# Adjacency chunks and later weights loaded one after the other, each on the landing of the one in front

### Which function is being tuned?

```python
# x: (8, 1024, 64), adj: (1024, 1024) of zeros and ones
h = relu(layernorm(x));  x = x + layer0(h, H, adj, W, ...)      # first layer
h = relu(layernorm(x));  x = x + layer1(h, adj, W1, b1, W2, b2) # three steps of adj @ v
h = relu(layernorm(x));  x = x + layer2(h, adj, Wh, W_out, ...) # attention over the graph
h = relu(layernorm(x));  x = x + layer3(h, adj, W)              # adj @ h, normalised by degrees

def layer0(x, H, adj, ...):
    h = x @ W
    alpha = softmax(where(H.T > 0, leaky_relu(h @ a_node), NEG))
    agg = alpha @ h                                       # one row for each of 64 hyperedges
    ...
    deg = maximum(adj.sum(-1), 1)
    industry = (adj / deg) @ (x @ W_ind)
    ...
```

### Which lines change?

Behind the issue of each chunk of the adjacency, SyncE waits until that chunk has landed. So chunk 1 is issued when chunk 0 is there, and so on, and w1 when chunk 3 is there. x and both parts of w0 are issued as before, and chunk 0 right behind them. The waits for the chunks at the end go, since they have been passed by then.

```diff
                 for i in range(T // CHUNK):
                     s = slice(i * CHUNK, (i + 1) * CHUNK)
                     eng.dma_start(adjT[:, s, :], adj_t[:, s, :]).then_inc(adj_in[i], 16)
+                    eng.wait_ge(adj_in[i], 16)
                 eng.dma_start(w1_s[:, :], w1).then_inc(w1_in, 16)
-                for s in (x_in, w0a_in, w0_in, w1_in, *adj_in):
+                for s in (x_in, w0a_in, w0_in, w1_in):
                     eng.wait_ge(s, 16)
```

### What did one profiled run look like?

One profiled execution on the slowest core, in us unless ns is written; L12 is line 12 of the kernel. 1 busy time (PEld: TensorE's weight loads), 2 busy tenths in 40 slices (PEclk: granted clock), 3 DMA queues, 4 the chain that ended last, 5 costly groups with the idle time before them and its releaser, 6 DMA issues.

```text
span 229.3 us, 6660 instructions; the slowest of 8 cores (227.3 to 229.3 us)
## 1 busy us (share of the span) xinstructions
PE 211.7 (92%) x2425; PEld 153.9 (67%) x2425; DVE 167.1 (73%) x431; ACT 116.6 (51%) x316; POOL 33.2 (14%) x64
## 2 busy tenths in 40 slices
PE   7979999899988999999999998899899987999891
PEld 7867755577877666767498887677665544678650
DVE  3575597877946998868995686988776678757551
ACT  2531136135436771513644589999965546574300
POOL 6240044858700300000000000000000000000000
PEclk9998999999999999999999999999999999999998
DMA  5999300000000297000000000000039900000001
GB/s 155 287 333 342 143 3 4 6 0 3 0 0 1 49 183 140 0 3 4 1 6 0 3 3 0 3 3 3 0 117 277 340 3 3 0 3 0 0 4 54
DMA packets 2197, 14.21 MB, mean 62 GB/s; under 512 B 240, under 2 KB 496, under 8 KB 880
## 3 DMA queue, kind: packets, MB, share of 16 engines
q1 hardware_dynamic: 2016, 11.64, 15.7%
q0 software_dynamic: 144, 2.10, 5.2%
HBM read 15.57 MB, written 0.26 MB: 69 GB/s over the span
## 4 chain that ended last, share of the span: by engine, by line
PE 68%; DVE 13%; issue 8%; DMA 4%; ACT 3%; POOL 1%; DVEq 1%; SPq 0%; ACTq 0%; POOLq 0%
PE ps L1122 9%; PE ps L1437 5%; PE ps L675 5%; PE ps L1800 4%; PE ps L1848 4%; DMA w_s<-w 4%; PE ps L1898 3%; PE ps L1464 3%; PE ps L1338 3%; PE ps L1837 3%; PE ps L1481 2%; DVE picks L2014 2%; PE ps L1828 2%; PE ps L179 2%; PE ps L1494 2%
## 5 line engine op out<-in xcount | busy, mean ns | idle before, releaser
L1579 ACT ACTIVATE adjM<-ps,nmax 128x128 f32<-128x128 f32 x64 | 22.7, 384 | 2.1 <-DVE nmax L1664 2.1
L1122 PE MATMUL ps<-adjT,hn 128*64 128x256 f32 x192 | 21.8, 382 | 0.0
L179 PE MATMUL ps<-ones 128*128 128x128 f32 x116 | 19.6, 321 | 1.6 <-POOL ones L468 1.6
L179 PEld LDWEIGHTS ps<-ones 128*128 128x128 f32 x116 | 17.6, 230 | 4.6 <-issue 4.5
L1122 PEld LDWEIGHTS ps<-adjT,hn 128*64 128x64 f32 x192 | 13.3, 137 | 7.4 <-issue 1.0
L1579 ACT ACTIVATION_READ_ACCUMULATOR adjM<-ps,nmax 128x1 f32 x64 | 14.4, 225 | 0.0
L504 POOL TENSOR_TENSOR dd<-dd,beta 128x640 f32<-128x640 f32 x8 | 10.9, 1370 | 21.1 <-DVE beta L957 14.5
L1356 DVE SCALAR_TENSOR_TENSOR picks<-picks 128x512 f32<-128x512 f32 x16 | 10.3, 687 | 3.9 <-PE ps L1800 3.9
L1481 PE MATMUL ps<-ident,adjM 128*128 128x128 f32 x64 | 9.8, 278 | 3.4 <-DVE adjM L1672 3.3
L1348 ACT ACTIVATE picks<-ps,w_s 128x512 f32<-128x512 f32 x16 | 10.1, 685 | 5.4 <-PE ps L1338 5.4
L1664 DVE TENSOR_REDUCE nmax<-ps 128x4 f32<-128x512 f32 x16 | 10.9, 686 | 2.0 <-PE ps L1470 2.0
(11 more groups left out here) (333 smaller groups left out, 481.7 us busy)
## 6 DMA issues: line engine op xcount, KB each, us to landing
adjT<-adj_t SPq DMA_DIRECT2D x8, 1024.0 KB, 13.6
adj<-adj_n POOLq DMA_DIRECT2D x1, 2048.0 KB, 16.4
w_s<-w SPq DMA_DIRECT2D x1, 1701.0 KB, 21.7
w_s<-w SPq DMA_DIRECT2D x1, 704.5 KB, 8.1
w_s<-w SPq DMA_DIRECT2D x1, 257.0 KB, 3.4
xs<-x SPq DMA_DIRECT2D x1, 256.0 KB, 2.7
out<-adj SPq DMA_DIRECT2D x2, 128.0 KB, 2.2
```

Source lines behind the costliest of these rows:

```text
L179: nc.tensor.matmul(bank[b][:, 0:P], ones[:, :], ones[:, :], start=True, stop=True)
L1122: mm = nc.tensor.matmul(hid_in[a][half(par), :], hn[:, q, :], adjT[:, q, at:at + HALF // 2], start=False, stop=q == T - 1, skip_group_chec ...
L1579: nc.scalar.activation(Pb[:, s % 2, par, i, :], bank[2 * (s % 2) + par][:, i * COLS:(i + 1) * COLS], ACT.Exp, bias=top_g[:, s, par, i:i + ...
```

### How fast was the old version?

| | |
|---|---|
| time, median of 3 runs | 231.53 us (229.72 to 231.82) |
| the profiled execution, its own time | 230.84 us |
| its span, from first to last instruction, slowest core (core 3) | 229.3 us |
| spans of the 8 cores | 227.3 to 229.3 us |
| granted TensorE clock, mean of each core | 0.989 to 1.000 |
| PE busy | 211.7 us, 92% |
| DVE busy | 167.1 us, 73% |
| ACT busy | 116.6 us, 51% |
| POOL busy | 33.2 us, 14% |
| SyncE's queue (q1), of the 16 DMA engines | 11.64 MB, 15.7% |

### What was predicted before the run?

The prediction took the first layer to be bound by dependent work of TensorE and VectorE; 231.5 us less 0.6 us gained at the start plus 0 for new waits gave 230.9 us, range 229.3 to 232.2 us.

### What happened to the run time?

Slower: a run takes 1.9% more time than it did.

| | before | after |
|---|---|---|
| time, median of four runs | 231.68 us | 235.50 us |
| the profiled execution, its own time | 230.84 us | 235.75 us |
| span of the slowest core | 229.3 us (core 3) | 234.2 us (core 5) |
| spans of the 8 cores | 227.3 to 229.3 us | 227.5 to 234.2 us |

The ratio of the means is 1.0186, with a 95% interval of 1.0109 to 1.0262: slower by 1.9%, where 230.9 us had been forecast. Now and then an execution is slow, some per cent longer than the others of the same kernel, and the ratios leave such runs out: here one of the four before, 234.24 us, so that before has a mean of 231.02 us over three.

A forecast was written before the change was run, and what follows sets the result against it.

The forecast's parts named there:

- When the loads land: Serial adjacency loads: at 5 us for a chunk alone, chunks land at about 13, 18, 23, 28 us, w1 at about 35 us.
- The way to the other side: A chunk alone takes 8.5 us, chunk 3 lands at about 39 us, time about 235 us; slower by over 1%: chance 0.06.
- No new wait arises, the cost is 0: On the first layer's chain: last chunk has 7 us to spare, w1 is first used at about 44 us; cost 0.
- 0.6 us gained at the start: VectorE's 1.33 us wait for w0's second part shrinks; at most 1.2 us come through, half counted, 0.6 us.

### Why was the prediction wrong?

**The main cause.** Making the chunks of the adjacency serial moved the 1.7 MB load of the later weights (w1): its rows were transferred from about 19 to 27 us before, and from about 28 to 38 us after, taking all cores together. When TensorE starts the sums of chunk 2, at 30.1 to 30.9 us, its next block of instructions is due, by DMA on a queue of its own. The packet started at 30.1 to 30.8 us on seven cores of the kernel before (at 32.25 us on the eighth, whose TensorE was that much behind), with no load under way, and at 31.5 to 34.6 us after the change. TensorE ran out of instructions in the middle of a gather (a run of 30 like matmuls, after the 24th) and stood for 0.89 to 3.12 us. On the four cores where it stood for 1.98 us or more its granted clock fell from 1.00 to 0.50 (2.4 to 1.2 GHz), between 0.5 us after the stop began and 1.5 us after it was over, and those cores took 231.6 to 234.2 us; the four that stood for 1.16 us or less kept the clock and took 227.5 to 227.8 us, no more than before. Two experiments take the chunks and w1 apart: with the chunks at once and w1 alone held back to about 28 us the kernel took 238.46 us, 3.5% more than the original; with the chunks serial and w1 held back to about 44 us it took 231.52 us, the same as the original (ratio 1.0018, 0.9981 to 1.0055). A third shows that the stop belongs to the instructions: with 12 instructions taken out ahead of it, it came 12 instructions later on five cores, and at an earlier border between blocks of instructions on the other three.

The Trainium skill, Runtime: NRT & Kernel Launch, "Instruction fetch mechanics", has each engine's instructions refilled in blocks of 16 KiB over its own DMA queue while it works. The trace agrees: the profile's page counts 21 packets and 0.34 MB on q8, the queue that follows TensorE, 16 KB each. The section calls the cost of crossing such a border "mostly hidden"; that is so in the kernel before, with no stop on any core at this place, and not in the changed one, with 3.08 us on its slowest core.

**When the loads land: right.** The prediction put the last chunk at 28 us and w1 at 35 us. The trace has 28.0 and 36.0 us on the slowest core, and 26.6 to 30.0 us and 33.7 to 38.4 us over the eight; a chunk alone took 5.3 us where 5 had been estimated. The sums of chunk 3 never waited for it. The way to the other side that the prediction named, a chunk alone at 8.5 us, did not come about; that its 235 us lie near the measured 235.50 us is chance.

**"No new wait arises, the cost is 0": the step that failed.** The prediction asked only which tensor each load brings, and compared its landing with its first use. A load can also hold up whatever else needs the DMA engines in that stretch. The profile's page of before names the other traffic (q8 and q14, "instruction"), and its slices show the DMA engines nearly empty from about 29 us on; the changed kernel filled that stretch. On core 5, the slowest, the fetch came 3.6 us late, about 0.5 us of that was slack, and 3.08 us were a stop.

**The clock: not thought of.** On the slowest core, core 5, the stop is less than half of the loss. It took 6.9 us longer than the same core before: 3.08 us of stop and an estimated 4.5 us from 9 us of work at half the clock, of which later waits took back some 0.7 us (idle times of 0.52 us before a gather and 0.15 us before the matmuls on rdeg are gone from the timeline). Core 0 stopped for 1.98 us and is 4.5 us longer. On cores 2 and 7 the stop is the larger part, 3.12 of 5.3 us and 2.53 of 4.2 us.

**0.6 us gained at the start: nothing came through.** The prediction read a wait of 1.33 us for the second part of w0 from core 3 of before and put it down to the chunks issued behind it. But w0 did not land sooner with fewer chunks behind it: 7.0 to 8.1 us after its issue on the eight cores before, 6.3 to 7.8 us after the change. In the mean it was there at 9.4 us both times. Core 3 had been the last of the eight, at 10.1 us. The first product with the adjacency started at 19.44 us in the mean over eight cores, against 19.43 us over the seven cores of before whose clock was full up to there. This term of the sum was 0, not 0.6 us.

**Queues.** The Trainium skill, DMA: Bandwidth & Descriptors, "Queues, rings and completion order", says that a DMA engine takes turns between its queues, a packet of typically 9 to 17 descriptors at a time. By that rule a fetch would wait for the piece of a load that an engine holds, not for one row of it. The trace agrees in size on core 5: w1 is 128 rows, 8 for each of 16 engines if they are spread evenly, 587 ns a row in the mean, so an estimated 4.7 us an engine, and the fetch waited 3.6 us, six rows long. It does not explain every late fetch. On cores 1, 3 and 4, where w1 was issued at 29.5 to 30.1 us, the fetch came at 31.5 to 32.0 us, within 0.2 us of w1's own first rows, after 2.3 to 2.7 us without any packet on the core; and w1's first rows came 2.1 to 2.3 us after its issue there, against 0.9 to 1.0 us on cores 0, 2, 5 and 6. With w1 held back to about 44 us one core still had its fetch 1.3 us late, with nothing else under way on it. What held the fetches there is open.

### What carries over to other kernels?

Free DMA time is not free of users: before a load is moved, look in the profile's page for the instruction queues, and ask at what times the engine on the critical path must fetch its next block. A releaser "issue" in the middle of a run of like matmuls, with no semaphore between them, was here the sign of a late fetch; taking a dozen instructions out ahead of it and seeing whether it moves by as many tells it apart from a wait for data. Put a big load where no fetch of that engine is due, and count a stop of TensorE with the slow clock behind it, which on the slowest core here cost more than the stop.

### What did the runs show that was not expected?

- A late block of instructions stops TensorE for 0.82 to 4.72 us, though nothing in its program changed. Its restart comes 1.3 to 1.5 us after the end of the packet's transfer in the changed kernel.
- Stops of about the same length did not always have the same result. Stops of 0.89 to 1.16 us left the clock at 1.00 on four of four cores of the changed kernel, while with w1 loaded beside chunk 0 the clock fell behind stops of 0.89 to 1.41 us on five of seven. Why is open.
- It need not be the load of w1. With w1 loaded beside chunk 0, the tail of chunk 3 stopped seven cores at the same matmul and the kernel took 233.94 us; with 12 instructions less at TensorE's start, a fetch that came at the end of chunk 2's transfer stopped three cores at about 23 to 24 us. Which load is in the way goes with where the borders of the instruction blocks fall.
- With the chunks serial and w1 at about 44 us, two of ten executions took 236.68 and 238.93 us. Neither was traced, so whether the serial order makes such executions more frequent is open.
- A fall of the clock at one core is enough for the whole time: in the profiled run before, core 3 had a granted clock of 0.66 from 15 to 20 us, with no change in the program, and was the slowest at 229.3 us.
